# First experts in three rounded passes with plain stores by slot, their rows gathered and summed image by image in the linear attention, and the second layer's weights split during the first experts

## The diff under test

First layer. `route` no longer loads d's w_in whole: SP loads it in 8 pieces of 128x512 through two buffers, and POOL makes the high part (a cast) and the low part (a subtract) of each. `route` keeps the slot of each token and choice as a table and leaves out the scatter list. `experts` uses the three rounded passes for both layers (for d one product of 512 columns per pass, L1773's form at half the width). The result of a tile of d is stored by SP, as a plain DMA of 128 rows in slot order; POOL only gathers. SP's order is: load piece n+2 of f's w_in, wait for the result of tile n, store it. f's w_in is split in the first 16 of the 71 tiles: ACT makes the high part at the end of its tile, DVE the low part at the end of its own.

Both layers' `experts` are straight code now, without loops; POOL's DMAs read the index columns where they are, without DVE's copies; POOL scatters (f only) three tiles behind instead of two, and the ring of results has eight buffers instead of four.

The combine of the first layer is gone. `linear_attention` starts with gathers by slot: for each image POOL issues four (two tiles, two choices), DVE multiplies them by the weight and adds them into T (four instructions), takes statistics and their aggregates; ACT computes the inverse deviation (logarithm and exponential), DVE the shift, and ACT normalises the image. POOL's order is: gather 0, two constants, gather 1, the mask's constants, gathers 2 and 3, then gather n and, from n = 8, the sum into T of image n-8. The weight split is gone from here. The second layer's routing, experts and combine keep their order.

```diff
+        self.by_slot = tables is not None
+        self.w_high, self.w_low = (k.sb(f"{tag}_{s}", [P, self.E, 2 * hidden], F32R) for s in ("w_high", "w_low"))
...
+        rows = P * self.SLOT_TILES if self.by_slot else TOK * self.TOP
+        self.y_dram = nc.dram_tensor(f"{tag}_results", [rows, C], F32, kind="Internal").ap()
...
+    def load(self, sp, i):
+        if i >= 2:
+            sp.wait_ge(self.low_ready, i - 1)
+        sp.dma_start(self.raw[:, i % 2, :], self.piece(self.dram, i)).then_inc(self.loaded[i % 2], 16)
+
+    def high_on_scalar(self, act, i):
+        act.wait_ge(self.loaded[i % 2], 16 * (i // 2 + 1))
+        self.nc.scalar.activation(self.piece(self.moe.w_high, i), self.raw[:, i % 2, :],
+                                  ACT.Copy).then_inc(self.high_ready, 1)
+
+    def high_on_pool(self, pool, i):
+        pool.wait_ge(self.loaded[i % 2], 16 * (i // 2 + 1))
+        self.nc.gpsimd.tensor_copy(self.piece(self.moe.w_high, i), self.raw[:, i % 2, :]).then_inc(self.high_ready, 1)
+
+    def low(self, eng, vector, i):
+        eng.wait_ge(self.high_ready, i + 1)
+        vector.tensor_tensor(self.piece(self.moe.w_low, i), self.raw[:, i % 2, :], self.piece(self.moe.w_high, i),
+                             ALU.subtract).then_inc(self.low_ready, 1)
...
+            def gather(n):
+                if n >= 4:
+                    pool.wait_ge(combined, n - 3)
+                for t in range(2):
+                    for c in range(2):
+                        tile = 2 * n + t
+                        nc.gpsimd.indirect_dma_start(
+                            yg[:, n % 4, t, c, :], None, first.y_dram,
+                            bass.IndirectOffsetOnAxis(ap=first.slot[:, c, tile:tile + 1],
+                                                      axis=0)).then_inc(gathered[n % 4], 16)
+
+            def add_output(n):
+                pool.wait_ge(heads_ready, n + 3)
+                t = T[:, 2 * n:2 * n + 2, :]
+                nc.gpsimd.tensor_tensor(t, t, heads[:, n % 2], ALU.add).then_inc(tok_ready, 1)
...
+            gather(0)
             nc.gpsimd.memset(v[:, :, :, C:], 1.0).then_inc(ones_ready, 1)
...
+            gather(1)
...
+            gather(2)
+            gather(3)
+            for n in range(4, N + 8):
+                if n < N:
+                    gather(n)
+                if n >= 8:
+                    add_output(n - 8)
...
-            pipeline(act, [(-1, transposed), (0, parts), (1, split.high(act))], N, 2)
+            pipeline(act, [(-1, transposed), (0, parts), (-2, normed), (-3, rstds)], N, 4)
...
-            pipeline(pe, [(2, output), (-1, transpose), (0, project), (1, sum_tokens)], N, 2)
+            pipeline(pe, [(-1, transpose), (0, project), (2, output), (1, sum_tokens)], N, 2)
...
+                dve.wait_ge(gathered[at.b4], 64 * (at.round + 1))
+                for c in range(2):
+                    if c == 1:
+                        dve.wait_ge(first_added, at.n + 1)
+                    for t in range(2):
+                        tile = 2 * at.n + t
+                        ins = nc.vector.scalar_tensor_tensor(
+                            tokens(tile), yg[:, at.b4, t, c, :], first.weight[:, c, bass.ds(tile, 1)], tokens(tile),
+                            ALU.mult, ALU.add)
+                    ins.then_inc((first_added, combined)[c], 1)
...
+            def moments(at, first_item, last):
+                dve.wait_ge(combined, at.n + 1)
+                token_statistics(nc, top, at.n).then_inc(stats_ready, 1)
+                dve.wait_ge(stats_ready, at.n + 1)
                 for t in range(2):
                     tile = 2 * at.n + t
-                    ins = nc.vector.tensor_scalar(
-                        xn[:, at.b, t, :], T[:, bass.ds(tile, 1), :].rearrange("p t c -> p (t c)"),
-                        top.ln_mean[:, bass.ds(tile, 1)], top.ln_rstd[:, bass.ds(tile, 1)], ALU.subtract, ALU.mult)
-                ins.then_inc(xn_ready, 1)
-
-            def features(at, first, last):
+                    ins = nc.vector.bn_aggr(mean_var[:, bass.ds(tile, 1), :].rearrange("p t s -> p (t s)"),
+                                            top.ln_stats[:, bass.ds(tile, 1), :].rearrange("p t s -> p (t s)"))
+                ins.then_inc(var_ready, 1)
...
-            pipeline(dve, [(2, normalise), (-2, normed), (0, features), (1, sums), (3, statistics)], N, 2)
-
-
-def route(nc, top, moe, router_dram, w_in_dram, w_out_dram):
+            pipeline(dve, [(-2, shifts), (0, features), (1, sums), (-3, combine_first), (-3, moments),
+                           (2, normalise), (3, statistics)], N, 4)
...
-            if not moe.split:
-                sp.dma_start(moe.w_in[:], w_in_dram).then_inc(moe.weights_in, 16)
             sp.dma_start(moe.w_out[:], w_out_dram).then_inc(moe.weights_in, 16)
+            if split is not None:
+                for i in range(split.pieces):
+                    split.load(sp, i)
...
+            if split is not None:
+                for i in range(split.pieces):
+                    split.high_on_pool(pool, i)
+                    split.low(pool, nc.gpsimd, i)
...
+            if moe.by_slot:
+                nc.vector.tensor_copy(moe.slot[:], slot[:])
...
+            if moe.by_slot:
+                return
...
+        if moe.by_slot:
+            @block.sync
+            def _(sp):
+                if split is not None:
+                    for i in range(2):
+                        split.load(sp, i)
+                for n in range(TILES_IN):
+                    if split is not None and n + 2 < split.pieces:
+                        split.load(sp, n + 2)
+                    sp.wait_ge(y_ready, n + 1)
+                    sp.dma_start(moe.y_dram[n * P:(n + 1) * P, :], y[:, n % RING]).then_inc(stored[n % RING], 16)
+                for b in range(RING):
+                    sp.wait_ge(stored[b], 16 * ((TILES_IN - b + RING - 1) // RING))
...
-            def gather(at, first, last):
-                wait_apart(pool, xg_ps, at.n + 1, passed)
-                wait_apart(pool, from_ready, at.n + 1, passed)
+            def gather(n):
+                if n >= 4:
+                    pool.wait_ge(xT_ps, n - 3)
                 nc.gpsimd.indirect_dma_start(
-                    xg[:, at.b4, :], None, moe.xn_dram,
-                    bass.IndirectOffsetOnAxis(ap=from_row[:, at.b4, :], axis=0)).then_inc(gathered[at.b4], 16)
-
-            def scatter(at, first, last):
-                wait_apart(pool, to_ready, at.n + 1, passed)
-                wait_apart(pool, y_ready, at.n + 3, passed)
...
-            pipeline(pool, [(-3, gather), (2, scatter)], SLOT_TILES)
...
+            for n in range(AHEAD):
+                gather(n)
+            for n in range(TILES_IN):
+                if n + AHEAD < TILES_IN:
+                    gather(n + AHEAD)
+                if not moe.by_slot and n >= 3:
+                    scatter(n - 3)
...
+                passes = ((xT, moe.w_high), (xT, moe.w_low), (xT_low, moe.w_high))
+                for i, (x, w) in enumerate(passes):
+                    if wide:
+                        for o, cols in ((GATE(n), slice(0, F)), (UP(n), slice(F, 2 * F))):
+                            ins = nc.tensor.matmul(o, x[:, n % 2, :], of_expert(w, n)[:, cols],
                                                    start=(i == 0), stop=(i == len(passes) - 1))
...
+                    else:
+                        ins = nc.tensor.matmul(ps[:, n % 2, 0:2 * F], x[:, n % 2, :], of_expert(w, n),
+                                               start=(i == 0), stop=(i == len(passes) - 1))
...
+            copy_x(0)
+            for n in range(TILES_IN + 1):
+                if n < TILES_IN:
+                    gate(n)
+                if n + 1 < TILES_IN:
+                    copy_x(n + 1)
+                if n >= 1:
+                    copy_h(n - 1)
+                if split is not None and n < split.pieces:
+                    split.high_on_scalar(act, n)
...
+            low_x(0)
+            for n in range(TILES_IN + 2):
+                if n + 1 < TILES_IN:
+                    low_x(n + 1)
+                if n < TILES_IN:
+                    hidden(n)
+                if n >= 2:
+                    result(n - 2)
+                if split is not None and n < split.pieces:
+                    split.low(dve, nc.vector, n)
...
+        first_tables = Tables(nc, Kit(nc, ctx), "d")
+        second = Moe(nc, Kit(nc, ctx), 512, "f", None)
         with ExitStack() as layer:
-            moe = Moe(nc, Kit(nc, layer), 256, "d")
-            experts_layer(nc, top, moe, d["d_router"], d["d_in"], d["d_out"])
+            k = Kit(nc, layer)
+            first = Moe(nc, k, 256, "d", first_tables)
+            first.allocate_lists(k)
+            with ExitStack() as routing:
+                route(nc, top, first, d["d_router"], d["d_out"], WeightSplit(nc, Kit(nc, routing), first, d["d_in"]))
+            with ExitStack() as running:
```

(9 more changed lines are left out.)

353 lines of the change are left out of this document (173 added, 180 removed).

## The computation

```python
t = t + moe_d(ln(t))         # 8 experts, best 2 of them per token, hidden 256
t = t + linear_attn(ln(t))   # elu(q)+1, elu(k)+1, 8 heads of 16, each image by itself
t = t + moe_f(ln(t))         # 8 experts, best 2 of them per token, hidden 512
# moe: logits = x @ router; w = softmax of the two largest;
# y_e = (silu(x @ gate_e) * (x @ up_e)) @ down_e; result = sum over the two of w * y_e
```

## Where the time went without the edit

| what | us |
|---|---|
| median of 3 timed runs | 1002.71 |
| lowest, highest | 1000.98, 1013.54 |
| span of the profiled execution | 1010.4 |
| first routing | 327.5 to 383.0 |
| first experts | 383.0 to 579.4 |
| combine of the first layer | 579.4 to 603.3 |
| linear attention | 603.3 to 694.4 |
| second routing | 694.4 to 750 |
| second experts | 750 to 986 |
| combine of the second layer, output | 986 to 1010 |

### Its profile

The page is one execution under the profiler, slowest core; times in us unless marked ns, Lnnn a source line. Parts: engine busy times, 40 slices in busy tenths (PEclk is TensorE's granted clock), DMA queues, the critical chain, the costliest instruction groups (busy, mean ns, idle before and its releaser), DMA issues. The chain is left out here.

```text
span 1010.4 us, 20225 instructions
## 1 busy us (share of the span) xinstructions
PE 780.5 (77%) x4782; PEld 575.9 (57%) x4783; DVE 560.3 (55%) x1764; ACT 463.5 (46%) x1117; POOL 464.2 (46%) x479
## 2 busy tenths in 40 slices
PE   3896979999987758888888406667478999999970
PEld 1675846666664654444444205555467888888860
DVE  6687846777773593323333286886473443344336
ACT  2993436677663343334343245442144433443434
POOL 5001354665650005777777542332014666666644
PEclk9998978999995658999999858885559999999995
DMA  2000000000000501111111141113201111111117
GB/s 93 1 0 21 1 1 2 1 0 0 0 2 1 209 1 32 50 50 49 48 49 47 30 180 45 42 52 110 78 6 30 41 42 42 41 42 43 41 26 249
DMA packets 24311, 45.39 MB, mean 45 GB/s; under 512 B 7315, under 2 KB 12891, under 8 KB 23888
## 3 DMA queue, kind: packets, MB, share of 16 engines
q1 hardware_dynamic: 15184, 27.20, 7.8%
q0 software_dynamic: 9088, 17.72, 6.2%
HBM read 30.21 MB, written 15.60 MB: 45 GB/s over the span
## 5 line engine op out<-in xcount | busy, mean ns | idle before, releaser
L1047 DVE TENSOR_REDUCE negmax<-ps 128x2 f32<-128x512 f32 x128 | 82.5, 688 | 51.8 <-PE ps L881 51.1
L1721 POOL DMA_INDIRECT f_xg<-f_normed,f_from_row x71 | 69.2, 975 | 87.9 <-DVE f_from_row L1845 65.6
L1721 POOL DMA_INDIRECT d_xg<-d_normed,d_from_row x71 | 69.4, 977 | 79.6 <-DVE d_from_row L1845 58.2
L1805 ACT ACTIVATE f_silu<-ps 128x512 f32<-128x512 f32 x71 | 42.5, 598 | 127.2 <-PE ps L1773 127.2
L1728 POOL DMA_INDIRECT f_results<-f_y,f_to_row x71 | 71.9, 1012 | 57.4 <-issue 29.3
L1839 DVE TENSOR_TENSOR f_xgT_low<-ps,f_xgT 128x128 fp32r<-128x128 f32 x71 | 20.7, 292 | 134.2 <-ACT f_xgT L1809 134.2
L788 ACT ACTIVATE prob<-ps 128x512 f32<-128x512 f32 x128 | 69.6, 598 | 44.4 <-PE ps L900 44.4
L1728 POOL DMA_INDIRECT d_results<-d_y,d_to_row x71 | 71.8, 1011 | 25.2 <-issue 19.9
L1767 PE MATMUL ps<-d_w_in,d_xgT 128*128 x142 | 77.9, 631 | 3.7 <-ACT d_xgT L1809 1.5
L1788 PE MATMUL ps<-f_w_out,f_hT 128*128 x568 | 75.2, 275 | 0.6 <-DVE f_y L1833 0.6
L1826 DVE TENSOR_TENSOR d_h<-ps,d_silu 128x256 f32<-128x256 f32 x71 | 30.1, 425 | 71.5 <-ACT d_silu L1805 71.5
(11 more groups left out here) (357 smaller groups left out, 2057.8 us busy)
## 6 DMA issues: line engine op xcount, KB each, us to landing
d_ys<-d_results SPq DMA_DIRECT2D x8, 512.0 KB, 6.4
raw_weights<-in_f_in SPq DMA_DIRECT2D x16, 256.0 KB, 2.7
f_ys<-f_results SPq DMA_DIRECT2D x8, 512.0 KB, 6.5
X<-in_x SPq DMA_DIRECT2D x4, 512.0 KB, 5.8
d_normed<-X SPq DMA_DIRECT2D x8, 256.0 KB, 2.0
d_w_in<-in_d_in SPq DMA_DIRECT2D x1, 2048.0 KB, 8.1
f_normed<-X SPq DMA_DIRECT2D x8, 256.0 KB, 2.0
f_w_out<-in_f_out SPq DMA_DIRECT2D x1, 2048.0 KB, 7.7
```

Source lines behind the costliest of these rows:

```text
L1047: nc.vector.tensor_reduce(negmax[:, :, h // HG, col:col + 1], ps[:, 2 + h % 2, :].rearrange("p (t k) -> p t k", t=2), AX_X, ALU.max, negat ...
L1721: nc.gpsimd.indirect_dma_start(xg[:, at.b4, :], None, moe.xn_dram, bass.IndirectOffsetOnAxis(ap=from_row[:, at.b4, :], axis=0)).then_inc(g ...
L1805: nc.scalar.activation(silu[:, at.b, :], GATE(at.b), ACT.Silu).then_inc(silu_ready, 1)
```

## Timing with the edit

Change in run time: -3.3%.

| | median us | runs | ratio to before (95% interval) |
|---|---|---|---|
| before, on the same chip | 1004.36 | 4 | |
| after | 975.35 (963.13 to 977.34) | 4 | 0.9672 (0.9600 to 0.9744) |

A forecast was written before the change was run, and what follows sets the result against it. The prediction took POOL to bound the first experts and TensorE, 95% busy, the second. Its terms, -31 + 10 - 1 - 9 = -31 us, taken from the median 1002.7, gave 971.7, said as 971; range 950 to 998.

The forecast's parts named there:

- case A: Whole kernel: the forecast itself, all terms as worked out, 971 us, in itself 958 to 984; chance 0.60.
- first experts, period 2.57 to 2.00: First experts: without POOL's scatter a chain sets the tile at 2.00 us, over 70 periods 40 us off.
- f's weights in the first tiles: First experts, first sixteen tiles: loads behind waiting stores on SP make 2.75 us per tile, +10 us, bounds 0 and +16.
- lead and tail: First experts' start and end: low part adds 0.4, index copies and last scatters' tail give back about 1.5, net -1.
- first routing: First routing: POOL's new casts and subtracts, 15 us, hold up DVE; two thirds charged, +10 us, bounds +2 and +15.
- combine and linear attention: Merged combine and linear attention: about 114 us against 115.0, -1 us, bounds -12 and +10.
- second experts: Second experts: straight code brings the period from 3.05 to 2.92 us, -9 us, bounds 0 and -10.
- D: Linear attention: POOL gathers hold DVE's second input, up to 62 us more, 1033 us in total; chance 0.07.
- C: Experts: TensorE's clock drops in the slowed first tiles, or straight code costs as much as the loop; 994 us, chance 0.19.
- B: First routing and sixteen tiles: charges mostly hidden, +3 and +2 instead, 15 us less, 956 us; chance 0.14.
- E: First experts: the result is not the bound on POOL's side; held refuted by the 1.85 tile, no chance given.
- signs for wrong: First experts' period above 2.2 us, DVE's multiply-adds above 1 us beside gathers, or second experts' period of 3.05.

The follow-up runs named there:

- x_fp32_first: Changed kernel with the first layer's gate and up product as one fp32 product, its weights not split in the routing; 951.55 us, 0.9411 of before.
- b_plain_store: Kernel before, with only the first experts' results sent as plain stores by SP instead of POOL's scatters; 968.64 us in one run.
- x_half_gathers: Changed kernel with two instead of four gathers per image in the linear attention, each used for both choices; 955.39 us in one run.
- x_lin_order: Changed kernel with POOL's constants ahead of the first gathers and its adds one image earlier in the linear attention; 968.69 us in one run.
- x_tail_dve: Changed kernel with the outputs of the last four images in the linear attention added by DVE instead of POOL; 965.37 us in one run.
- x_loop_second: Changed kernel with the second experts put back into the loop form of the kernel before, index copies included; 982.58 us in one run.
- x_sp_order_3buf: Changed kernel with SP's stores two tiles further behind the loads and three raw-piece buffers in both splits; 959.35 us, 0.9589 of before.

## Afterwards

### Why the prediction was right, step by step

Forecast 971 us, measured 975.35; the case A it rested on is the one that came. The mechanisms were right, and the size of the sum owes part to luck, as the terms show:

| term | predicted | measured | by |
|---|---|---|---|
| first experts, period 2.57 to 2.00 | -40 | 70 x (2.57 - 2.02) = -38.5 | settled tile |
| f's weights in the first tiles | +10 | +9.9 | first fifteen periods, 40.19 - 15 x 2.02 |
| lead and tail | -1 | -3.7 | what is left: -32.3 + 38.5 - 9.9 |
| first routing | +10 | +4.7 | stages |
| combine and linear attention | -1 | +2.1 | stages |
| second experts | -9 | -8.2 | stages |

**First experts.** The chain built from the earlier trace rows was right in each link: products 1.01 (496.46 to 497.47), silu to copy 0.28, copy to low part 0.30, low part to the next product 0.43. The forecast had 0.98, 0.28, 0.30 and 0.43; the 0.02 between 2.00 and 2.02 is in the products. That the passes do not pay by themselves (1.99 against 1.85 in the forecast) was measured as 2.02 against 1.85 in x_fp32_first. That POOL's scatter was the excess was measured by b_plain_store: with it alone the stage gains 44.5.

**The sixteen tiles.** Forecast 2.75 per tile, ScalarE's high parts are 2.76 apart. SP's order was the cause, as said: with the store two tiles later and a third buffer no wait is left, and the stage is 8.3 us shorter (10.4 by the estimate without the slow clock).

**Lead and tail** failed in size. The step counted 1.5 us given back by "the index copies and the last scatters' tail". It left out that before, the block ended 4.7 us behind POOL's last instruction (574.73 to 579.45). In the changed kernel POOL's last gather starts at 538.2, 14.7 us before the next block, so this is covered: from the last gate and up product to the next block it is 6.0 us instead of 11.0. The lead was under-sized in turn: from the first gather to the first product 5.4 us instead of 3.7, where 0.4 was forecast.

**First routing** was over-sized by a factor of two. The mechanism was right (1.37 beside POOL's subtract, 0.42 without). The step that failed is "I take two thirds of 15". POOL is busy 14.3 us in the stretch, but DVE's instructions grew by 5.9: POOL waits for its pieces between them, the reductions pass, and an instruction that finds POOL at work waits only for what is left of POOL's (the 1.37 us of L1671 start at 350.00 and POOL's subtract ends at 351.09). And 1.2 us went off on the other side, which the working did not count (36.7 before, 35.5 in x_fp32_first for the same part of the routing): 0.7 of it goes in the second routing too, with the index copies, and the other 0.5 is left for the scatter list that is no longer made, which no run tests apart. 4.7 = 5.9 - 1.2.

**Combine and linear attention.** Forecast 114, measured 117.1, inside the bounds, but with two errors that partly cancel, which is luck. The working has 12.4 us to the first multiply-add, 9.5 + 78 = 87.5 for the sixteen images and 14 for the end; measured are 12.5, 83.0 and 21.6. DVE's step was taken as 5.6 to 6.0; it is 5.5, and with half of POOL's gathers 4.9 (x_half_gathers). So POOL's gathers set the stage, which had 18 us more to give than "the same as POOL's 5.9" suggests. In turn nothing was charged for the order in which POOL and DVE wait for each other (6.4, x_lin_order) and for POOL's end of the block (5.5, x_tail_dve). The forecast was right in the net: the gathers cost about what the plain read saved.

**Second experts.** -9 was read off the one tile in straight code in the earlier trace rows; the loop form with its index copies put back costs 8.5 (x_loop_second). Right.

**The rivals.** D (gathers hold DVE's second input) is refuted: 346 ns per multiply-add beside gathers, 345 with half of them, and four in 1.26 to 1.29 us throughout. This is the first row of this case with two SBUF inputs beside a gather, and it agrees with what the Trainium skill (SBUF — State Buffer, "Who interferes with whom") marks as inferred. C (the clock falls in the slowed tiles, or straight code costs as much as the loop) did not come. The second half is refuted by x_loop_second, the first by the changed kernel's own slowed tiles (window): TensorE is busy 72% of the time, and granted the full clock.

```profile
404.00:412.00 8.00, 5.75 (x33) 4.19 (x32) 3.66 (x11) 3.69 (x12) 3.78 (x4) 1.00 0.57 152
```

The price that C put on a slow clock is real, though: the first three tiles of x_sp_order_3buf at 0.57, right behind the routing, took 2.70 us each. B (charges hidden) came half true in the routing alone, where 4.7 stands against B's +3. E stays refuted.

**The signs.** Those for right that came: 2.02 us from tile 17 on and high parts 2.76 apart before, ScalarE waiting for raw pieces, DVE instructions of over 1 us beside POOL's casts and subtracts, the linear attention between 110 and 118 us, the second experts' period near 2.92 (2.94). Two did not: the first routing took 61.6 us and not 65, and POOL was busy 63% of the linear attention and not above 80%. The second is a slip of the working: its 1.28 us per gather has 0.30 of idle time in it, which the profile does not count as busy. None of the signs for wrong came.

**The sum.** -31 was forecast against the profiled span's -36.3. The 5.3 between them are: first routing -5.3, first experts -1.3, linear attention +3.1, second experts +0.8, second routing -3.9 (of this -3.2 the granted clock), and +1.3 ahead of the first routing and behind the second experts. So the one large miss, the first routing, is half hidden by the linear attention's miss the other way. The medians differ by 29, since the profiled execution of before lay above its median; 3 to 5 us of such a difference of single executions are the clock in the router products, and up to 8 the clock ahead of the first routing.

### What to carry to other kernels

When a tile's period is set by one engine's queue (here POOL's gather and scatter), take work off that queue first and measure it alone: the plain store brought 44.5 us by itself, and the rounded passes that came with it cost 18.5 again in two stages. A load issued behind a store that waits for a result is only as early as that result; let stores lag. And look at what POOL does last in a block: behind indirect transfers its end is only free if something else still runs. Before reading a few microseconds out of two totals, compare the granted clock of the stretches that the edit leaves alone.

### What the hardware showed that I had not expected

A block in which POOL issued indirect transfers ends late (the linear attention): 5.57 us idle on POOL behind its last instruction with 64 transfers in the block, 2.95 with 32, 0.33 with none; with POOL's last instruction 10.5 us ahead of the next block, DVE waits only 0.31. The 102 router products of one program took 15.6 us in one execution and 20.1 in another, by the granted clock (0.91 and 0.67): in the slower one it fell from the 2.4 to the 1.2 GHz level while TensorE was busy throughout. Fills by POOL, which read nothing, leave two-input instructions of DVE alone but stretch its small copies (0.50 against 0.23).
